# Weight sums made by GpSimd at every use instead of stored and reloaded, with the start and the side loads reordered, in a transformer-like layer on eight cores

## The edit

GpSimd makes the sums of every pair at every use; `w_sc`, its stores and its loads are gone, and every pair's load is the two halves of 1024 KB. The three tap matrices get places of their own (`O_TAP`) and are loaded once instead of once a group; the scan's output matrix is loaded once into the first of them. The store of a group's activations and the load of a later group move up by one slot. At the start, group 0's activations are loaded ahead of `in_wx`, whose eight parts have a semaphore each; the fold runs over `k` outermost in six PSUM banks; ScalarE does the squares, mean and root before it copies out the taps; GpSimd begins when the squares of group 0 are summed; the combinations of group 0's activations are made in two steps, with a wait each.

```diff
+O_TAP = (O_SIDE, O_SIDE + 1024, O_GT)
-FIRST = [s for s, pair in enumerate(PAIRS) if first_use(*pair)]
-MADE = [s for s, pair in enumerate(PAIRS) if s in FIRST or pair[0] == "down"]
@@ SyncE, load_pair
                 for p in range(2):
-                    n = 2 * (s % 2) + p
-                    if s - 2 in FIRST:
-                        e.wait_ge(w_out[n], ...)
-                    if s in MADE:
-                        at = 2 * (i % 2) + p
-                        src = ...
-                        e.dma_start(out=pv(O_W + n * WS, 2048), in_=src).then_inc(w_in[n], 16)
-                    else:
-                        e.dma_start(out=pv(O_W + n * WS, WS), in_=ap_wsc[number, p]).then_inc(w_in[n], 16)
+                    n, at = 2 * (s % 2) + p, 2 * (i % 2) + p
+                    src = ...
+                    e.dma_start(out=pv(O_W + n * WS, 2048), in_=src).then_inc(w_in[n], 16)
@@ SyncE, start
+            load(0, ap_in)
             for k in range(DC):
-                e.dma_start(out=pv(P_INX + k * 1024, 1024), ...).then_inc(inx_in, 16)
-            load(0, ap_in)
+                e.dma_start(out=pv(P_INX + k * 1024, 1024), ...).then_inc(inx_in[k], 16)
@@ SyncE, slots
             load(1, ap_in)
+            for j in range(3):
+                e.dma_start(out=pv(O_TAP[j], 1024), in_=ap_vsc[j]).then_inc(taps_in, 16)
-                    if t == 5 and 0 < q < NP:
-                        load_side("vt", q - 1, 0)
-                        load_side("vt", q - 1, 1)
-                    if t == 6 and 0 < q < NP:
-                        load_side("vt", q - 1, 2)
...
+                    if t == 7 and 0 < q < NP:
+                        store_x2(q - 1)
                     if t == 8 and 0 < q < NP:
-                            store_x2(q - 1)
-                    if t == 9 and 0 < q < NP:
+
                         e.wait_ge(x_out, 16 * DC * q)
                         load(q + 1, ap_in if q + 1 < NP else ap_xsc)
@@ GpSimd
-            for f, s in enumerate(MADE):
+            e.wait_ge(sq_sum, DC)
+            for s in range(len(PAIRS)):
                 for p in range(2):
...
                     e.tensor_tensor(out=a(S4), in0=a(A12), in1=a(S2), op=ALU.subtract).then_inc(combined, 1)
-                    if s not in FIRST:
-                        continue
-                    e.wait_ge(combined, 2 * f + p + 1)
-                    e.dma_start(out=ap_wsc[number, p], in_=pv(O_W + n * WS, WS)).then_inc(w_out[n], 16)
@@ TensorE, seven
-                    if p == 6 and s in MADE:
-                        e.wait_ge(combined, 2 * MADE.index(s) + 2)
+                    if p == 6:
+                        e.wait_ge(combined, 2 * s + 2)
@@ TensorE, fold
-            e.wait_ge(fold_ev, DC)
-            e.wait_ge(inx_in, 16 * DC)
-            for d in range(DC):
-                if d == 4:
-                    aux(("mean", 0))
-                    aux(("msq", 0))
-                if d >= 4:
-                    e.wait_ge(vt_ev, d - 3)
+            e.wait_ge(wt_ev, DC)
+            for k in range(DC):
+                e.wait_ge(fold_ev, k + 1)
+                e.wait_ge(inx_in[k], 16)
+                for d in range(6):
+                    mm = e.matmul(PS[:, d, :384], ..., start=k == 0, stop=k == DC - 1, skip_group_check=True)
+                if k == 5:
+                    aux(("mean", 0))
+                if k == 6:
+                    aux(("msq", 0))
+            mm.then_inc(fold_mm, 1)
+            e.wait_ge(var_ev, 1)
+            for d in (6, 7):
                 for k in range(DC):
...
@@ ScalarE, start
+            squares(0, range(DC))
+            mean_out(0)
+            root1(0)
             for d in range(DC):
-                if d == 1:
-                    squares(0, range(DC))
-                e.wait_ge(fold_mm, d + 2)
+                e.wait_ge(fold_mm, max(2, d - 3))
...
-                if d == 3:
-                    mean_out(0)
-                if d == 5:
-                    root1(0)
@@ VectorE, start
-            combine_ln(0, 0)
-            combine_ln(0, 2)
-            e.wait_ge(fold_mm, 10)
+            for which in (0, 1), (2, 3):
+                combine_ln(0, 0, which)
+                combine_ln(0, 2, which)
+            e.wait_ge(fold_mm, 5)
```

More of the change, by code:

```diff
@@ L1 @@
-import itertools
 import numpy as np
@@ L146, in index @@
     return 2 * q + i if kind == "z" else 2 * (q - NP) + i
-def first_use(kind, q, i):
-    return kind != "down" and q == (NP if kind == "ow" else 0)
-FIRST = [s for s, pair in enumerate(PAIRS) if first_use(*pair)]
-MADE = [s for s, pair in enumerate(PAIRS) if s in FIRST or pair[0] == "down"]
 def build_nc():
@@ L176, in build_nc @@
     ap_csc = dram("woc_sc", [128, 1024], "Internal")
-    ap_wsc = dram("w_sc", [20, 2, 128, WS], "Internal")
     with ExitStack() as es:
@@ L184, in build_nc @@
         sem = lambda n: es.enter_context(nc.semaphore(n))
-        small_in, win_in, inx_in, ones = sem("small_in"), sem("win_in"), sem("inx_in"), sem("ones")
-        pw_in = [sem("pw_in%d" % k) for k in range(DC)]
+        small_in, win_in, ones = sem("small_in"), sem("win_in"), sem("ones")
+        pw_in, inx_in = [sem("pw_in%d" % k) for k in range(DC)], [sem("inx_in%d" % k) for k in range(DC)]
         x_in = [sem("x_in0"), sem("x_in1")]
         w_in, combined = [sem("w_in%d" % i) for i in range(4)], sem("combined")
-        w_out = [sem("w_out%d" % i) for i in range(4)]
-        side_in = [sem("side_in0"), sem("side_in1")]
+        taps_in, woc_back = sem("taps_in"), sem("woc_back")
         prm_a, prm_v = sem("prm_a"), sem("prm_v")
@@ L274, in build_nc @@
         for what in order:
-            b = {("msq", 0): 4, ("wout", NP, 1): 0, ("wout", NP, 2): 4, ("wout", NP, 3): 2}.get(what, 6)
+            b = {("wout", NP, 1): 0, ("wout", NP, 2): 4, ("wout", NP, 3): 2}.get(what, 6)
             aux_bank[what] = b
@@ L280, in build_nc @@
         yg_count = {what[1:]: n + 1 for n, what in enumerate(w for w in order if w[0] == "wout")}
[L283 to L293, removed]
-            else:
-                e.wait_ge(aux_mm, aux_count["wout", NP + 1 if q == NP else q, 3])
         def banks_of_pair(e, b, kind, q, i):
@@ L325, in _ @@
         def _(e):
-            side_of = {b: n for n, b in enumerate(side_blocks)}
             def load(q, src):
@@ L338, in load_pair @@
                     e.wait_ge(mm_of[k], 7 * (index(k, g, j) + 1))
-                number = {"up": i, "down": i, "z": 16 + i, "ow": 18 + i}[kind]
                 for p in range(2):
-                    n = 2 * (s % 2) + p
-                    if s - 2 in FIRST:
-                        e.wait_ge(w_out[n], 16 * sum(1 for f in FIRST if f <= s - 2 and f % 2 == s % 2))
-                    if s in MADE:
-                        at = 2 * (i % 2) + p
-                        src = {"z": ap_wz, "ow": ap_ow}[kind][at] if kind in ("z", "ow") else \
-                            (ap_w1 if kind == "up" else ap_w2)[i // 4, at]
-                        e.dma_start(out=pv(O_W + n * WS, 2048), in_=src).then_inc(w_in[n], 16)
-                    else:
-                        e.dma_start(out=pv(O_W + n * WS, WS), in_=ap_wsc[number, p]).then_inc(w_in[n], 16)
[L352 to L357, removed]
+                    n, at = 2 * (s % 2) + p, 2 * (i % 2) + p
+                    src = {"z": ap_wz, "ow": ap_ow}[kind][at] if kind in ("z", "ow") else \
+                        (ap_w1 if kind == "up" else ap_w2)[i // 4, at]
+                    e.dma_start(out=pv(O_W + n * WS, 2048), in_=src).then_inc(w_in[n], 16)
             def store_x2(g):
@@ L373, in _ @@
                 e.dma_start(out=pv(P_PW + k * 1024, 1024), in_=ap_pw[k * 128:(k + 1) * 128, :]).then_inc(pw_in[k], 16)
+            load(0, ap_in)
             for k in range(DC):
-                e.dma_start(out=pv(P_INX + k * 1024, 1024), in_=ap_inx[k * 128:(k + 1) * 128, :]).then_inc(inx_in, 16)
-            load(0, ap_in)
+                e.dma_start(out=pv(P_INX + k * 1024, 1024), in_=ap_inx[k * 128:(k + 1) * 128, :]).then_inc(inx_in[k], 16)
             load_pair("up", 0, 0)
@@ L407, in _ @@
                             load_pair("ow", ow_in(q, t), i)
+                    if t == 7 and 0 < q < NP:
+                        store_x2(q - 1)
                     if t == 8 and 0 < q < NP:
-                            store_x2(q - 1)
-                    if t == 9 and 0 < q < NP:
                         e.wait_ge(x_out, 16 * DC * q)
                         load(q + 1, ap_in if q + 1 < NP else ap_xsc)
-                    if q in (NP, NP + 1) and t == WOUT_SLOTS[0]:
-                        load_side("woc", q + 2, 0)
                 if q == NP - 1:
@@ L417, in _ @@
                     load_pair("z", q - 1, 1)
-                    load_side("vt", q, 0)
-                    load_side("vt", q, 1)
                     load_pair("z", q, 0)
-                    load_side("vt", q, 2)
                     load_pair("z", q, 1)
-                    load_side("woc", NP, 0)
```

(60 more changed lines are left out.)

## The program it belongs to

```python
x = L0_attn_T                                        # (4, 4096, 1024)
x = x + 0.5 * ffn(layernorm(x), w1, b1, w2, b2)      # gelu(x @ w1 + b1) @ w2 + b2, 1024 -> 4096 -> 1024
x = x + attn(layernorm(x))
x = x + 0.5 * ffn(layernorm(x), w1, b1, w2, b2)
# attn(T): Tn = T / rms(T) * norm_scale; xp, z = split(Tn @ in_w.T + in_b)
#   xp = pointwise(depthwise_conv3(xp)); two scans over time (forward, backward), state 64 each
#   y = (y_forward + y_backward) * sigmoid(z); return T + y @ out_w.T + out_b
```

## The kernel as it stood

| what | value |
|---|---|
| median time | 3830.03 us |
| lowest time | 3821.79 us |
| profiled execution | 3819.82 us, span of its slowest core 3818.3 us |
| TensorE matmul busy | 3748.5 us, 98% of the span |
| of it the seven products (L514), 16128 matmuls | 3550.6 us (24.7 us for one of 144 pairs) |
| VectorE busy | 1529.3 us, 40% |
| ScalarE busy | 556.7 us, 15% |
| GpSimd busy | 819.7 us, 21%, 637 instructions |
| moved by DMA | 525.99 MB, mean 138 GB/s |
| granted TensorE clock, mean of the cores | 0.993 to 0.994 of full speed |
| chain that ended last | TensorE 93%, DMA 3%, VectorE 2% |

### Profiler output for the unedited kernel

One profiled execution on the slowest core, in us unless ns is written; L12 is line 12 of the kernel. 1 busy time (PEld: TensorE's weight loads), 2 busy tenths in 40 slices (PEclk: granted clock), 3 DMA queues, 4 the chain that ended last, 5 costly groups with the idle time before them and its releaser, 6 DMA issues.

```text
span 3818.3 us, 45266 instructions; the slowest of 8 cores (3801.5 to 3818.3 us)
## 1 busy us (share of the span) xinstructions
PE 3748.5 (98%) x16960; PEld 3201.9 (84%) x16960; DVE 1529.3 (40%) x1958; ACT 556.7 (15%) x961; POOL 819.7 (21%) x637
## 2 busy tenths in 40 slices
PE   7999999989999899999999999999999999999999
PEld 5888888878888788888888888888888888888888
DVE  5323455424544245442374522442334422452222
ACT  1101121011210111100121200120111210111001
POOL 1444421321221122112202122212122220222222
PEclk9999999999999999999999999999999999999999
DMA  6444433473232723333267333334333433333332
GB/s 197 163 161 151 158 122 117 144 188 121 105 127 105 177 112 122 133 124 132 102 199 241 121 122 127 133 140 159 124 119 128 166 122 154 122 122 142 117 115 79
DMA packets 79542, 525.99 MB, mean 138 GB/s; under 512 B 7264, under 2 KB 12512, under 8 KB 39392
## 3 DMA queue, kind: packets, MB, share of 16 engines
q1 hardware_dynamic: 66880, 461.67, 33.8%
q0 software_dynamic: 3456, 44.04, 2.9%
q10 hardware_dynamic: 8992, 17.39, 2.0%
HBM read 451.77 MB, written 71.30 MB: 137 GB/s over the span
## 4 chain that ended last, share of the span: by engine, by line
PE 93%; DMA 3%; DVE 2%; issue 1%; DVEq 1%; POOL 0%; POOLq 0%; ACT 0%; ACTq 0%; SPq 0%
PE ps L514 89%; PE ps L481 2%; DMA pool<-w_sc 2%; DVE pool L823 2%; PE ps L493 1%; PE ps L589 1%; PE ps L577 0%; DVEq L822 0%; DMA pool<-wz_s 0%; PE ps L470 0%; DVE pool L831 0%; DMA pool<-vt_sc 0%; PE ps L471 0%; DMA pool<-pw_w 0%; DMA pool<-w1s 0%
## 5 line engine op out<-in xcount | busy, mean ns | idle before, releaser
L514 PE MATMUL ps<-pool 128*128 128x256 f32 (+3 forms) x16128 | 3550.6, 382 | 33.4 <-DMA pool<-w_sc 22.1
L514 PEld LDWEIGHTS ps<-pool 128*128 128x128 f32 x16128 | 3050.7, 189 | 532.5 <-issue 46.9
L823 DVE TENSOR_TENSOR pool<-ps,pool 128x512 f32<-128x512 f32 (+4 forms) x1036 | 733.1, 708 | 2076.8 <-PE ps L514 1971.5
L445 POOL TENSOR_TENSOR pool<-pool 128x512 f32<-128x512 f32 x152 | 195.2, 1284 | 2804.6 <-DMA pool<-w2s 2454.1
L823 DVE TENSOR_TENSOR pool<-pool 128x512 f32<-128x512 f32 (+5 forms) x724 | 649.2, 897 | 158.4 <-ACT pool L628 98.5
L628 ACT ACTIVATE pool<-pool,smalls_s 128x256 f32<-128x256 f32 (+6 forms) x528 | 292.1, 553 | 615.2 <-DVE pool L823 573.1
L628 ACT ACTIVATE pool<-ps 128x528 f32<-128x528 f32 (+5 forms) x112 | 64.4, 575 | 1307.1 <-PE ps L514 1089.9
L447 POOL TENSOR_TENSOR pool<-pool 128x512 f32<-128x512 f32 x152 | 201.4, 1325 | 118.8 <-issue 100.9
L448 POOL TENSOR_TENSOR pool<-pool 128x512 f32<-128x512 f32 x152 | 212.0, 1395 | 0.0
L450 POOL TENSOR_TENSOR pool<-pool 128x512 f32<-128x512 f32 x152 | 205.7, 1353 | 21.9 <-issue 0.4
L628 ACT ACTIVATE pool<-pool 128x512 f32<-128x512 f32 (+2 forms) x144 | 92.1, 639 | 622.5 <-DVE pool L823 502.4
(11 more groups left out here) (30 smaller groups left out, 152.5 us busy)
## 6 DMA issues: line engine op xcount, KB each, us to landing
pool<-w_sc SPq DMA_DIRECT2D x136, 1792.0 KB, 11.1
pool<-w2s SPq DMA_DIRECT2D x128, 1024.0 KB, 7.0
w_sc<-pool POOLq DMA_DIRECT2D x24, 1792.0 KB, 8.5
pool<-w1s SPq DMA_DIRECT2D x16, 1024.0 KB, 10.2
pool<-x_sc SPq DMA_DIRECT2D x4, 2048.0 KB, 13.3
pool<-gate_sc ACTq DMA_DIRECT2D x16, 512.0 KB, 10.0
out_fm<-pool SPq DMA_DIRECT2D x32, 256.0 KB, 8.5
pool<-T_fm SPq DMA_DIRECT2D x3, 2112.0 KB, 17.6
```

Of the source, the lines that this page charges most:

```text
L445: e.tensor_tensor(out=a(S1), in0=a(A21), in1=a(A22), op=ALU.add)
L514: mm = e.matmul(PS[:, BANK[p] + i, :n], pv(O_W + (2 * (s % 2) + i) * WS + which + k * 128, 128), moving(kind, q, operand, k, n), start=p i ...
L823: return e.tensor_tensor(out=out, in0=a, in1=b, op=op)
```

## Measured

The kernel needs nearly the same time, 0.36% less.

The changed kernel is slightly faster: its times are 3806.4 to 3808.5 us against 3818.5 to 3830.0 us of before (mostly 3819 to 3822 when that kernel was run again), a ratio of 0.9964 with a 95% interval of 0.995 to 0.9977. That is about 14 us less, where 32 us less were forecast.

The account below looks back on a forecast made before the run. TensorE was taken to set the end, leaving its 70 us of idle time or new waits to change. Sum: 3826 - 20 (stored-sum waits) - 18 (start) + 6 (VectorE meeting GpSimd) = 3794 us, 8 in 10 between 3772 and 3826.

Parts of the forecast that it names:

- both expected gains: At least 20 us from the removed waits for stored sums, and 18 us at the start.
- the term for what the change makes worse: 6 us added, as more of VectorE's operations between SBUF tiles meet GpSimd and its waits of 7.2 us may double.
- Base: The starting time of 3826 us, taken between the two closest times of the kernel before.
- The two waits for stored sums: Of 22.1 us of waits at least 20 return: loads of 1024 KB, earlier store, next group's load one pair earlier.
- The start: Normalizing begins some 16 us earlier through reordered loads, GpSimd held and earlier square root; second pair 16 to 20, counted 18.
- Sums in time: A pair's sums are ready 18 to 22 us after its load's issue; TensorE needs the first at 28 us.
- the cost of the down pairs: Down pairs already get their sums from GpSimd at each use, and were said to cost 3.0 us in all.
- The queue, not seen: The store a slot earlier was counted only among the reasons for regaining at least 20 us of waits.
- VectorE beside GpSimd, mis-sized: VectorE's operations between SBUF tiles meet GpSimd more often; its waits of 7.2 us may double, 6 us added.
- TensorE's busy time taken as fixed: TensorE is busy 3748.5 of 3818.3 us with unchanged large products; only the 70 us idle can change, or new waits open.
- The strongest way to slower: VectorE's evictions slow from 0.7 to 1.3 us, holding TensorE 2 us in each of 68 pairs: 3930 us; slower by over 2%: 0.04.

## Looking back

### Why the prediction was wrong

The forecast was 32 us less; some 14 were measured. The direction was right and both expected gains came, together larger than forecast: 42 us where 38 were counted. What failed was the term for what the change makes worse: 6 us were allowed, 28 us were paid. The main cause of the small result is that two thirds of a gain of 42 us were given back in one stretch of 490 us: 12 us to the store of a group's finished activations, which had moved ahead of a load of weights in SyncE's order, and 16 us more than before to VectorE slowed by GpSimd, where TensorE waits for it. The chip shows both. With the store of group 3 put back the kernel took 3796 instead of 3807 us; with GpSimd's sums left out for ten pairs in the middle it took 3787; with both it took 3776.

Step by step:

- **Base.** The forecast started from 3826 us, between two times of before. Further executions of the same kernel lie mostly at 3819 to 3822. That step was 5 us too high.
- **The two waits for stored sums.** At least 20 us were expected back. By matched products the stretch with both waits gave 28.7 us: all waits of TensorE there fell from 24.9 to 0.7 us, and the same products were busy for 949.5 instead of 954.1 us, at a mean granted clock of 1.00 instead of 0.99 of 2.4 GHz. The reason was partly right: with the store and the next load put back to their old slots in all groups, the waits of 12.4 and 9.7 us did not return and only one of 3.2 us did, so the load of 1024 KB instead of 1792 KB did most of it, not the earlier store.
- **The start.** 18 us were expected, 13.7 came. VectorE's run of 14 additions next to GpSimd shrank from 17.4 to 11.0 us as argued, and ended at 48.7 us instead of 65.5. But the mean's product was put behind six of eight parts of the fold on TensorE, which were themselves waiting until 33.4 us for `in_wx`; it ran at 59.8 us, 11 us after its data was there. The square root therefore came 10.7 us earlier, not 16. This is read from the traces; no run moved the product.
- **Sums in time.** That GpSimd would have each pair's sums ready in time held: in the changed kernel TensorE waited 1.5 us for it, once, behind the late load below. But the 3.0 us that the forecast took for the cost of the down pairs were no such cost: 1.9 us of them were the second pair of the start, 1.1 us a z pair at its first use at 758 us.
- **The queue, not seen.** The forecast counted the store's move by one slot only as a help. In groups 1 and 2 two z pairs (gate projection) follow slot 7, and their loads are issued ahead of the store. Group 3 has none there: SyncE stood at the store, which needs the last residual of slot 7, and the load of slot 8 left at 1660.4 us instead of about 1640. It landed in 8.7 us, GpSimd needed 11 us more, and TensorE waited 7.5 and 1.5 us; the 16 products between took 6.45 us instead of 3.73, at a granted clock of 0.61. With the old order in this one group the waits and 11 us went away.
- **VectorE beside GpSimd, mis-sized.** The forecast saw that VectorE's operations between SBUF tiles would meet GpSimd more often, but priced it evenly, as a doubling of 7.2 us. It depends on where. In the groups VectorE has slack: in the stretch with the two old waits TensorE's waits for it are 0.6 us before and 0.7 after, and from slot 9 of group 4 to the end only 0.9 us were lost. In the middle, where z and ow products, the scan and two layer norms follow each other, GpSimd was idle before the change from 1872 to 2014 us and again from 2067 to beyond 2150 us; now it makes sums there, and VectorE's additions took 1.4 us each instead of 0.76. Leaving those sums out gave 21 us: the 16 us, and the 4.2 us of an old wait for the tap matrices, whose end had hidden part of the loss.
- **TensorE's busy time taken as fixed.** The forecast let the change act on the 70 us in which TensorE was idle. The busy time came out the same, 3748.5 and 3749.0 us, but only because gains and losses of clock met: with both losses removed it was 3738.5 us for the same products.
- **The strongest way to slower** (4 in 100) was that VectorE's reads of PSUM would slow from 0.7 to 1.3 us beside GpSimd and hold TensorE up in each of 68 pairs. The traces speak against it: operations of VectorE with one operand in PSUM took 692 ns on average before and after. Of its TENSOR_TENSOR operations only those with both operands in SBUF grew, as the groups of VectorE show for the changed kernel:

```profile
L770 DVE TENSOR_TENSOR pool<-ps,pool 128x512 f32<-128x512 f32 x524 | 362.7, 692 | 1026.8 <-PE ps L455 975.2 <-ACT pool L578 34.2 <-issue 0.9
L770 DVE TENSOR_TENSOR pool<-pool 128x528 f32<-128x528 f32 x309 | 296.3, 959 | 59.6 <-ACT pool L578 33.9 <-issue 1.3
```

The second was 875 ns before. The Trainium skill, page "SBUF — State Buffer", section "Who interferes with whom", says that a VectorE instruction with two SBUF inputs contends with a GpSimd instruction that reads SBUF, and that one with at most one SBUF input, outside the two-port modes, does not. The same page of the Trainium skill, section "SBUF: two separate sides", says that of the two the one that starts first has the shared ports for its whole instruction, and the other is blocked. The traces agree on who contends: 0.76 to 1.4 us for the one kind, 692 ns unchanged for the other, while GpSimd's own operations grew from 1.27 to mostly between 1.5 and 1.7 us. Who held the ports at which moment they do not show.

The sum with measured terms: 3821 - 28.7 - 13.7 + 12.3 + 16.0 + 0.9 = 3807.8 us, against measured 3806.4 to 3808.5. The terms are one difference between two traces, cut into stretches, so they have to add up; what shows the causes of the two losses are the runs.

### What to carry to other kernels

A transfer that is moved earlier in an engine's program order moves every later one behind its wait: check each iteration that lacks the work which used to lie between, since the one without it pays. Work given to GpSimd is priced by where it falls, not by its share of the span: look for the stretches in which VectorE works between SBUF tiles and TensorE waits for it, and keep GpSimd out of those alone. Here a stored copy for just the pairs in the middle would be the thing to try; it was not tried.

### What the runs showed of the hardware

A wait of TensorE can cost more than its length. Timeline of TensorE in the changed kernel, the same two kinds of statistics products after a wait of 5.5 us and 7 us later:

```profile
2088.20 1.19 PE L413 MATMUL ps<-pool,ones_d 128*128 128x256 f32 x2 [5.52 <-DVE pool L770]
2089.19 1.06 PE L414 MATMUL ps<-pool,ones_d 128*128 128x256 f32 x2
2090.41 5.41 PE L455 MATMUL ps<-pool 128*128 128x256 f32 x16 [0.16 <-issue]
2095.66 0.59 PE L413 MATMUL ps<-pool,ones_d 128*128 128x256 f32 x2
```

Right after the wait they run at half speed, as at 1.2 instead of 2.4 GHz (the mean granted clock between 2088 and 2096 us is 0.63), and the 16 products behind them take 5.4 us, which at full clock take 3.7. Behind a wait of 1.7 us at 2011 us the same 16 products took 3.69 us. Without the waits TensorE's busy time for the same instructions fell from 3749.0 to 3740.8 us with no sums in the middle, and to 3738.5 us with both edits (each on its slowest core): 10.5 of the 32 us regained were clock, not waiting.
